# Block-diagonal keys and values of two cross-attentions laid out by DMA in the stage in front, and their scores taken as pairs of 64-row products

**Trace summary.** The page is one execution under the profiler, slowest core; times in us unless marked ns, Lnnn a source line. Parts: engine busy times, 40 slices in busy tenths (PEclk is TensorE's granted clock), DMA queues, the critical chain, the costliest instruction groups (busy, mean ns, idle before and its releaser), DMA issues. The chain is left out here.

```text
span 1508.9 us, 22844 instructions
## 1 busy us (share of the span) xinstructions
PE 1301.1 (86%) x7398; PEld 898.9 (60%) x7398; DVE 910.8 (60%) x2060; ACT 710.9 (47%) x1860; POOL 648.6 (43%) x706
## 2 busy tenths in 40 slices
PE   2997999999999999589986998798988870799994
PEld 2786457557547547468843786343444330799994
DVE  5775767777776875667745675667674540244443
ACT  2564467467557547356622564235444440344440
POOL 4453653872782782621104121000356567255550
PEclk9998999999999999779986999899999995799997
DMA  6930000000000000000000000000011100777866
GB/s 231 415 134 1 0 1 2 1 1 2 1 1 2 1 1 2 1 1 1 1 1 0 1 1 1 1 1 0 27 58 53 42 27 5 263 289 282 291 225 258
DMA packets 42395, 99.03 MB, mean 66 GB/s; under 512 B 8534, under 2 KB 24634, under 8 KB 41640
## 3 DMA queue, kind: packets, MB, share of 16 engines
q1 hardware_dynamic: 31272, 83.36, 14.7%
q0 software_dynamic: 8704, 13.17, 2.6%
q10 hardware_dynamic: 2304, 1.05, 0.2%
HBM read 67.06 MB, written 35.23 MB: 68 GB/s over the span
## 5 line engine op out<-in xcount | busy, mean ns | idle before, releaser
L1439 PE MATMUL moh_banks<-sb_moh_wp,moh_x_t 128*128 128x512 f32 x480 | 221.2, 603 | 3.6 <-ACT moh_prod L1515 3.2
L1684 DVE TENSOR_TENSOR moh_prod<-moh_banks,moh_gated 128x1024 f32<-128x1024 f32 x96 | 117.0, 1219 | 57.0 <-PE moh_banks L1439 45.0
L1439 PEld LDWEIGHTS moh_banks<-sb_moh_wp,moh_x_t 128*128 128x128 f32 x480 | 87.1, 192 | 96.9 <-issue 83.6
L1008 POOL DMA_INDIRECT buffers<-mx_rows,mx_slot_u x128 | 125.6, 981 | 40.4 <-issue 40.4
L1201 DVE TENSOR_TENSOR ex_hid<-ex_ps,ex_sil 128x480 f32<-128x480 f32 x64 | 42.1, 658 | 137.0 <-PE ex_ps L1120 114.0
L1120 PE MATMUL ex_ps<-ex_x_t,ex_w 128*128 128x160 f32 x768 | 117.2, 303 | 0.5 <-DMA ex_w<-in_l_experts 0.5
L1515 ACT ACTIVATE moh_prod<-moh_banks,moh_gated 128x64 f32<-128x64 f32 x384 | 83.9, 329 | 67.1 <-PE moh_banks L1439 41.6
L1674 DVE TENSOR_REDUCE moh_ntop<-moh_banks 128x1 f32<-128x512 f32 x120 | 77.2, 685 | 62.8 <-PE moh_banks L1377 62.5
L1732 POOL TENSOR_TENSOR moh_half<-moh_spread 128x640 f32<-128x640 f32 x32 | 50.3, 1582 | 142.6 <-DVE moh_spread L1666 142.6
L1120 PEld LDWEIGHTS ex_ps<-ex_x_t,ex_w 128*128 128x128 f32 x768 | 108.4, 193 | 1.0 <-DMA ex_w<-in_l_experts 0.9
L1524 ACT ACTIVATE moh_probs<-moh_banks,moh_ntop 128x512 f32<-128x512 f32 x120 | 81.7, 687 | 47.5 <-DVE moh_ntop L1674 47.5
(11 more groups left out here) (394 smaller groups left out, 3026.4 us busy)
## 6 DMA issues: line engine op xcount, KB each, us to landing
ex_w<-in_l_experts SPq DMA_DIRECT2D x64, 576.0 KB, 6.9
chosen<-zero_rows SPq DMA_DIRECT2D x16, 512.0 KB, 14.8
ex_w<-chosen SPq DMA_DIRECT2D x16, 512.0 KB, 7.5
buffers<-no_tokens SPq DMA_DIRECT2D x10, 772.0 KB, 23.6
ex_rows<-buffers SPq DMA_DIRECT2D x16, 482.5 KB, 4.0
sb_moh_wp<-in_moh_wp SPq DMA_DIRECT2D x1, 3840.0 KB, 18.5
buffers<-mx_rows,mx_slot_u POOLq DMA_INDIRECT x128, 2.4
chosen<-ex_out,ex_rows POOLq DMA_INDIRECT x80, 4.7
```

Source lines behind the costliest of these rows:

```text
L1008: nc.gpsimd.indirect_dma_start(g.buffers[:, :], bass.IndirectOffsetOnAxis(ap=slot_u[:, s, j, k:k + 1], axis=0), rows[:, s, j, k, :], None, ...
L1439: nc.tensor.matmul(banks[:, e, :], x_t[:, b % 2, j, :], w["moh_wp"][:, kind * ME + e, :], start=True, stop=True).then_inc(projected, 1)
L1684: nc.vector.tensor_tensor(prod[:, s, e:e + width, :].rearrange("p e (h d) -> p e h d", h=MH), banks[:, e:e + width, :].rearrange("p e (h d ...
```

**Starting point.**

| what | value |
|---|---|
| median of 3 runs (lowest, highest) | 1509.57 us (1507.4, 1509.85) |
| the profiled execution, its own time | 1511.17 us |
| its span in the trace | 1508.9 us |
| TensorE busy | 1301.1 us, 86% of the span |
| VectorE, ScalarE, GpSimd busy | 910.8, 710.9, 648.6 us |
| set-up of l1x, 632 to 652 us: granted TensorE clock, TensorE busy | 0.50, 11.97 us |
| tiles of l1x, 652 to 760 us: granted TensorE clock, TensorE busy | 0.94, 103.80 us |

**Computes.**

```python
# x: 4 x 512 x 128, ctx: 4 x 77 x 128, 16 heads of 8 numbers
def xattn(x, ctx, Wq, bq, Wk, bk, Wv, bv, Wo, bo):
    q = heads(layernorm(x) @ Wq + bq)          # 4 x 16 x 512 x 8
    k = heads(ctx @ Wk + bk)                   # 4 x 16 x 77 x 8
    v = heads(ctx @ Wv + bv)
    p = softmax(q @ k.T / sqrt(8))
    return merge(p @ v) @ Wo + bo
x = x + tanh(g_ffn[0]) * mixture_of_heads(layernorm(x))   # stage in front of l1x
x = x + tanh(g_xattn[1]) * xattn(x, ctx, ...)             # l1x
x = x + tanh(g_ffn[1]) * gated_units(layernorm(x))        # ffn1, in front of l2x
x = x + tanh(g_xattn[2]) * xattn(x, ctx, ...)             # l2x
```

**Patch.** A new class lays out keys and values: the stage in front clears the two blocks on GpSimd, projects keys and values for the coming attention on TensorE, turns the values (four transposes), and SyncE's queue then copies each head's part to its place, in 16 transfers for the keys and 25 for the values, the latter in pieces of 8 numbers (32 bytes). The mixture of heads does so in its last batch and lends the space; the gated units do so from their start. A new attention function for l1x and l2x has no set-up of that kind. Since head h's keys have numbers only in their own 8 rows, heads 0 to 7 lie in rows 0 to 63 and heads 8 to 15 in rows 64 to 127: scores are four products of 64 rows and 308 columns, in pairs on the two halves of the rows, each into its own bank. Maximum, subtraction and exponential go in two halves of 616 columns, and ScalarE copies the output product before VectorE adds it.

```diff
+class Laid:
...
+    def product(self, pe, i, bank):
+
+        after(pe, self.kv_kept, i)
+        self.nc.tensor.matmul(bank[:, 0:BATCH * KEYS], self.weights["wk" if i == 0 else "wv"], self.g.ctx_t[:, :, :], start=True,
+                              stop=True).then_inc(self.kv_made, 1)
+
+    def keep_product(self, act, i, bank):
+        act.wait_ge(self.kv_made, i + 1)
+        self.nc.scalar.activation(self.kv_t[:, i, :], bank[:, 0:BATCH * KEYS], ACT.Identity,
+                                  bias=self.weights["bk" if i == 0 else "bv"]).then_inc(self.kv_kept, 1)
+
+    def turn(self, pe, bank):
+        pe.wait_ge(self.kv_kept, 2)
+        for b in range(BATCH):
+            last = self.nc.tensor.transpose(bank[0:KEYS, b * P:(b + 1) * P], self.kv_t[:, 1, b * KEYS:(b + 1) * KEYS], self.g.ident)
+        last.then_inc(self.rows_made, 1)
+
+    def keep_rows(self, act, bank):
+        act.wait_ge(self.rows_made, 1)
+        self.nc.scalar.copy(self.rows[:, :, :], bank[0:KEYS, 0:BATCH * P].rearrange("k (b d) -> k b d", b=BATCH)).then_inc(self.rows_kept, 1)
+
+    def clear_keys(self):
+        self.nc.gpsimd.memset(self.k_bd[:, :, :, :], 0.0).then_inc(self.cleared, 1)
+
+    def clear_values(self, pool):
+        self.nc.gpsimd.memset(self.v_bd[:, :, :, :, 0:HDIM], 0.0).then_inc(self.cleared, 1)
+        self.nc.gpsimd.tensor_copy(self.v_bd[:, :, :, :, HDIM], self.g.head_of_row[:, None, :, :].to_broadcast([P, BATCH, CHUNKS, HEADS])
+                                   ).then_inc(self.cleared, 1)
+        pool.wait_ge(self.cleared, 3)
+
+    def lay_out(self, sp):
+
+        sp.wait_ge(self.cleared, 3)
+        sp.wait_ge(self.kv_kept, 1)
+        for h in range(HEADS):
+            own = slice(h * HDIM, (h + 1) * HDIM)
+            sp.dma_start(self.k_bd[own, :, h, :], self.kv_t[own, 0, :].rearrange("p (b k) -> p b k", b=BATCH)).then_inc(self.made, 16)
+        sp.wait_ge(self.rows_kept, 1)
+        for h, lo, hi in self.pieces:
+            c, first = lo // P, lo - h * KEYS
+            sp.dma_start(self.v_bd[lo - c * P:hi - c * P, :, c, h, 0:HDIM],
+                         self.rows[first:first + hi - lo, :, h * HDIM:(h + 1) * HDIM]).then_inc(self.made, 16)
+        sp.wait_ge(self.made, self.count)
...
+def cross_attention_halved(nc, g, name, scale, gate, out_bias, weights, laid):
...
+            def scores(k, s, b):
+                after(pe, q_kept, k + 1)
+                after(pe, scores_read, (k - 1) * 2 + b + 1)
+                for r in range(2):
+                    rows, h = slice(r * ROWS, (r + 1) * ROWS), 2 * PER * r + PER * b
+                    nc.tensor.matmul(ps_s[:, 2 * b + r, 0:WIDE], q_t[rows, s, :], k_bd[rows, k // TPB, h:h + PER, :],
+                                     start=True, stop=True).then_inc(scored, 1)
+
+            def step(k, s):
+                if within(k, TILES):
+                    scores(k, s, 0)
+                    scores(k, s, 1)
+                after(pe, p_kept, min((k - 1) * 4, TILES * 4))
+                if within(k - 2, TILES):
+                    after(pe, mixed_made, k - 1)
+                    nc.tensor.transpose(turned_m, mixed[:, s, :], g.ident).then_inc(m_moved, 1)
+                if within(k + 1, TILES):
+                    after(pe, xn_made, k + 2)
+                    nc.tensor.transpose(turned_x, xn[:, 1 - s, :], g.ident).then_inc(x_moved, 1)
+
+                def turn_probs(lo, hi):
+                    for c in range(lo, hi):
+                        n = P if c < CHUNKS - 1 else LAST
+                        last = nc.tensor.transpose(ps_p[0:n, c, :], probs[:, 1 - s, c * P:c * P + n], g.ident)
+                        if c in (3, 7, CHUNKS - 1):
+                            last.then_inc(p_moved, 1)
+                if within(k - 1, TILES):
+                    after(pe, exped, 2 * k)
+                    turn_probs(0, 8)
+                if within(k - 2, TILES):
+                    after(pe, m_kept, k - 1)
+                    after(pe, taken_out, k - 2)
+                    nc.tensor.matmul(product, m_t[:, s, :], wo, start=True, stop=True).then_inc(out_made, 1)
+                if within(k + 1, TILES):
+                    after(pe, x_kept, k + 2)
+                if within(k - 1, TILES):
+                    turn_probs(8, CHUNKS)
+                if within(k + 1, TILES):
+                    nc.tensor.matmul(query, weights["wq"], x_t[:, 1 - s, :], start=True, stop=True).then_inc(q_made, 1)
+                if within(k - 1, TILES):
+                    after(pe, taken_out, k - 1)
+                    for c in range(CHUNKS):
+                        n = P if c < CHUNKS - 1 else LAST
+                        if c in (0, 4, 8, 9):
+                            after(pe, p_kept, (k - 1) * 4 + (0, 4, 8, 9).index(c) + 1)
+
+                        h, end = (c * P // KEYS, (c * P + n - 1) // KEYS + 1) if c else (0, HEADS)
+                        last = nc.tensor.matmul(by_head[:, h:end, :], p_t[0:n, 1 - s, c, :],
+                                                v_bd[0:n, (k - 1) // TPB, c, h:end, :], start=c == 0, stop=c == CHUNKS - 1)
+                    last.then_inc(pv_made, 1)
...
+                def keep(i):
+                    after(act, p_moved, (k - 1) * 3 + i + 1)
+                    nc.scalar.copy(p_t[:, 1 - s, i * 4:i * 4 + 4, :], ps_p[:, i * 4:i * 4 + 4, :]).then_inc(p_kept, 1)
+                if within(k - 1, TILES):
+                    after(act, pv_made, k - 2)
+                    keep(0)
+                if within(k - 2, TILES):
+                    after(act, out_made, k - 1)
+                    after(act, x_added, k - 3)
+                    nc.scalar.copy(delta[:, s, :], product).then_inc(taken_out, 1)
+                if within(k - 1, TILES):
+                    keep(1)
+                if within(k + 1, TILES):
+                    after(act, q_made, k + 2)
+                    after(act, scored, k * 4)
+                    nc.scalar.activation(q_t[:, 1 - s, :], query, ACT.Identity, bias=weights["bq"]).then_inc(q_kept, 1)
+                if within(k - 1, TILES):
+                    after(act, p_moved, k * 3)
+                    nc.scalar.copy(p_t[:, 1 - s, 8, :], ps_p[:, 8, :]).then_inc(p_kept, 1)
+                    nc.scalar.copy(p_t[0:LAST, 1 - s, 9, :], ps_p[0:LAST, 9, :]).then_inc(p_kept, 1)
+                if within(k + 2, TILES):
+                    after(act, x_moved, k + 1)
+                    nc.scalar.activation(xn[:, s, :], g.x[:, k + 2, :], ACT.Identity, scale=g.norm[:, k + 2, 1:2],
+                                         bias=centre[:, k + 2:k + 3]).then_inc(xn_made, 1)
+                if within(k, TILES):
+                    for b in range(2):
+                        after(act, shifted, k * 2 + b + 1)
+                        pr = probs[:, s, :].rearrange("p (r b c) -> p b r c", r=2, b=2)[:, b, :, :]
+                        nc.scalar.activation(pr, pr, ACT.Exp, scale=scale).then_inc(exped, 1)
...
+                    after(dve, p_moved, (k - 1) * 3)
+                    for b in range(2):
+                        wide = [P, 2, PER, KEYS]
+                        pr = probs[:, s, :].rearrange("p (r b h k) -> p b r h k", r=2, b=2, k=KEYS)[:, b, :, :, :]
+                        src = ps_s[:, 2 * b:2 * b + 2, 0:WIDE].rearrange("p r (h k) -> p r h k", k=KEYS)
+                        highest = top[:, s, :].rearrange("p (r b h) -> p b r h", r=2, b=2)[:, b, :, :]
+                        after(dve, scored, k * 4 + 2 * b + 2)
+                        nc.vector.tensor_reduce(highest, src, AX.X, ALU.max).then_inc(topped, 1)
+                        after(dve, topped, k * 2 + b + 1)
+                        nc.vector.tensor_tensor(pr, src, highest[:, :, :, None].to_broadcast(wide), ALU.subtract).then_inc(shifted, 1)
...
+                    if not more and p in (1, 3):
+                        laid.product(pe, p // 2, turn)
+                    if not more and p == 5:
+                        laid.turn(pe, turn)
...
+                if b == BATCH - 1:
+                    pool.wait_ge(projected, BATCH * PARTS * ME)
+                    pool.wait_ge(summed, BATCH * SUMS)
+                    laid.clear_keys()
+                    laid.clear_values(pool)
...
             turn_next(0)
-            every_batch(pe, body)
+            laid.product(pe, 1, spare)
+            body(0, False, True)
+            laid.turn(pe, spare)
+            for b in range(1, BATCH):
+                body(b, True, b + 1 < BATCH)
             turn_back(BATCH - 1)
...
-        mixture_of_heads(nc, g, gate(4))
-        cross_attention(nc, g, "l1x", HDIM ** -0.5, gate(1), w["l1x_bo"],
-                        weights={n: w["l1x_" + n] for n in ("wq", "wk", "wv", "bq", "bk", "bv")})
...
+        with ExitStack() as span:
+            wide_space = span.enter_context(nc.sbuf_tensor("wide_space", [P, 2 * ME * MH * MD], F32))[:, :]
+            room = w["moh_wp"].rearrange("p c d -> p (c d)")
```

(192 more changed lines are left out.)

12 lines of the change are left out of this document (10 added, 2 removed).

**Forecast.** Bounds: the key and value set-up heading each cross-attention, and TensorE in the tile loop. Sum: 1509.6 - 39.0 (set-up) - 26.2 (loops) + 4 (projections, transposes) + 1 (drain copies) = 1449.4 us; predicted 1450, range 1437 to 1469.

**After the run.** Run time went down by 3.0%.

The changed kernel takes 1464.24 us (median of 4 runs, 1463.84 to 1464.79) against 1509.71 us for the kernel before, a ratio of 0.9701 with a 95% interval of 0.9684 to 0.9718: 45.5 us less. The profiled execution's own time is 1463.84 us and its span 1461.5 us.

A forecast was written before the change was run, and what follows sets the result against it.

The forecast's parts named there:

- Set-up: Head of both cross-attentions: the wait for spreading keys and values goes, 19.5 us saved in each, 39.0 us.
- The loops: Tile loops of both cross-attentions, TensorE the limit: 0.82 us saved a tile, 26.2 us over 32 tiles.
- the scores: Score products of a tile: 64-row products overlap, so 2.19 us becomes 1.37, saving 0.82 us a tile.
- the 5.3 of the forecast: Loop step of the attentions: TensorE at 5.3 us a tile, with VectorE (4.6 us) and ScalarE staying behind it.
- an extra copy in each drain: Drains of the attention loops: one copy more in each adds 1 us in all.
- The gated units: Stage before l2x: added projections and transposes cost about 2 us; lengthening by clears and transfers counted as 0.
- The transfers: 41 transfers on an idle queue in each stage in front: 0.86 us each, 35 us of issue, 0 counted.
- The way to the other side: Transfers of 32-byte pieces cost 2.1 us each, 86 us a stage, outlasting both stages; kernel near 1536 us; slower 0.04.
- The head mixture: Stage before l1x, TensorE nearly full: two added projections and four transposes cost about 2 us.

**Why the prediction was right, and where its size was off.**

The kernel was forecast at 1450 us, and 1464.24 us were measured (before: 1509.71 us): faster, as forecast, by 45.5 us where 59.6 were forecast. The main cause is twofold. The set-up of keys and values has left the head of both cross-attentions, and the steps of their loops went from 6.09 to 5.49 us because two 64-row score products overlap on TensorE. With keys and values laid out in the stage in front as in the change, but the old loop, the kernel took 1483.96 us, so that part gives 25.3 us net; the new loop gives 19.7 more. With the score products taken over all 128 rows, and nothing else changed, it took 1491.37 us and the step was 6.26 us: without the pairs the loop gains nothing.

- **Set-up: 39.0 us forecast, 38.6 measured.** From the start of the block to the first normalised tile it was 19.82 us, and now is 0.51, in both attentions.
- **The loops: 26.2 us forecast, 17.4 measured with the drains (the last tiles of each loop, when the pipeline empties).** From the first normalised tile to the next stage it was 110.5 and 109.8 us in the two attentions, and now is 101.1 and 101.7. That TensorE is the limit, and that 64-row products overlap, was right; VectorE, which the forecast put at 4.6 us a tile, was busy 4.38. The Trainium skill's TensorEngine Tiling (Array Packing) says under Key Properties that "Different tiles can execute LdWeights and Matmul in parallel". The trace agrees: the four score products of a tile took 1.24 us in pairs, and with all 128 rows the step was 0.77 us longer, though a product by itself lasted 0.42 us in both.

  For the scores the forecast was too careful: from 2.19 to 1.37 us was forecast, and they went from 2.16 to 1.24, a saving of 0.92 and not 0.82. What was mis-sized is the rest of the step, held to stay as it was. It grew by 0.32 us, so that the step saved 0.60. The value products must wait for ScalarE's copy of the output product, which shares their bank; before, it lay in a score bank, and they followed 0.22 us behind the start of the query product, not 0.30. They also take longer until the next scores can start, 2.36 us where it was 2.18. The last 0.06 us lie in what TensorE does between the scores and the query product. With the output product moved out of the shared bank and behind the query product the step was 5.31 us, the 5.3 of the forecast: that accounts for 0.18 of the 0.32 us. That kernel still took 1464.86 us. In its profiled execution the last step of each attention took 1.3 and 2.2 us longer than in the changed kernel, and stages that it does not touch 2.9 us.

  The second part of the miss is that only 13 steps in each attention save the full 0.60 us, and starts and drains less: 32 steps would be 19.2 us, and 17.4 came. The 1 us that was forecast for an extra copy in each drain is near what was found: from the last tile's division to the next stage it was 5.13 and 4.83 us, and now is 5.54 and 5.59, together 1.2 us more.
- **The gated units: +2 us forecast, +7.9 measured.** This is the other mis-sized term. The forecast counted projections and transposes, said that the clears go to a queue that stands idle, and did not ask whom they hold up. GpSimd's clears and VectorE's scaling of the weights begin together, and each scaling lasts as long as the clear or copy beside it: 4.38, 4.59 and 1.47 us instead of 0.36, 0.35 and 0.35. The first batch was normalised 10.2 us into the stage instead of 0.8. With the clears moved behind the first batch the scalings were back at 0.36 us and the stage 4.6 us shorter; but then the second batch's four normalising instructions lasted 7.59 us instead of 1.11 and TensorE idled 2.88 us for what VectorE does behind them. The kernel took 1461.44 us. So the clears cause at least 4.6 of the 7.9 us, and by that idle time most of the 3.3 us that are left; some 0.4 us (an estimate, 3.3 less 2.88) remain for projections, transposes and all else. The Trainium skill's SBUF — State Buffer says, under Who interferes with whom, that VectorE and GpSimd share a pair of ports as an exclusive lock, which `tensor_scalar` between two places in SBUF can need and `tensor_reduce` on this chip never does. The trace agrees with both: the scalings were held for a whole clear, while the head mixture's maxima kept their 1.29 us under a clear of the same size. Those maxima read PSUM and the scalings SBUF, and the runs do not part the two differences.
- **The transfers: no time forecast on the path, none found.** 35 us of issue were estimated and 33.9 and 33.2 us measured (12.31 + 21.54; 11.66 + 21.51); the last was issued 23.1 and 9.3 us before the next block. The way to the other side, transfers that outlast the stages, did not come about.
- **The head mixture: +2 us forecast, +2.2 found** at the start of l1x. That the two sizes agree says little: in the profiled executions of the changed kernel and its four variants, in all of which the head mixture does the same work, l1x began at 633.7 to 635.5 us, 1.7 to 3.5 us later than in the one profiled execution before, and no run takes the added work out of the head mixture alone. The expert stages came out 1.5 us shorter in the profiled execution. They were untouched, and between the executions profiled here they ranged from 568.7 to 573.1 us, so no cause is sought.

The miss of 14 us is therefore about 8 in the loops with their drains (17.4 instead of 25.2, the forecast's own 1 us for the drains taken off) and about 6 in the gated units.

**What to carry to other kernels.**

Work that is moved to an idle engine has to be checked against what the other engines do in the same microseconds, not only against that engine's own queue: a memset of 4.2 us made a scaling of 0.36 us last 4.4, while maxima read from PSUM under a clear of the same size lost nothing. Where two products of at most 64 rows can go to the two halves of the rows and to different banks, count their gain from a pair that the trace already shows. Then look for the next wait in the step, as a copy that frees a shared bank can take a fifth of a microsecond back on every tile.

**What the runs showed that was not expected.**

- A held instruction of VectorE can be held through two clears. In the run with the output product in another bank, the first scaling lasted 8.68 us, from 735.68 until the second of two clears (4.21 and 4.36 us) was over; in the changed kernel the same instruction came through between them after 4.38 us.

```profile
735.68 8.68 DVE L2243 TENSOR_SCALAR ffn_wg<-sb_ffn_wg_int 128x384 f32<-128x384 int32 x1 [1.98 <-PEq L106]
```

- TensorE's clock in the last microseconds of an attention is worth 2 us. The last tile's value products of l2x took 2.43 us in the changed kernel, where the granted clock was 0.83 over the last 12 us, and 4.35 us with the output product in another bank, where it was 0.59. The shorter step need not be the reason: with keys and values laid out in front but the old loop, whose step is 6.09 us, they took 4.34 us at 0.57, and in the kernel before, with the same step, 2.40 us. In all of these kernels TensorE idled only 0.7 to 0.8 us before it went on to the last tile. What decides whether the clock falls ahead of these products or behind them was not tried.
